# Attention on Trainium2: when a window's reciprocal is issued, and when its context is normalised

## The diff under test

The reciprocal of a window is no longer issued at that window's end but inside the next one: after the third chunk's mask in window 0 (for window 3 of the head before) and at step 2 of window 1 (for window 0), at step 0 of windows 2 and 3. The normalisation of window 3 of the head before moves from the end of window 0 to step 1 of window 1, and that of window 0 moves from step 7 to step 8 of window 1. Windows 2 and 3 keep their normalisation at step 7. The number of instructions is the same.

```diff
@@ -397,9 +397,19 @@
         ctx_done = []
         pending_norm = []
 
+        def emit_recip():
+            ent = pending_norm[-1]
+            (cp, wb, hh, ww, tok_lpv_last, _) = ent
+            lp = l_ps[wb]
+            tok_recip_bank[wb] = P.do(
+                "vector", (lambda v, lp=lp: v.reciprocal(recl[:, :], lp[0:1, :])),
+                waits=[tok_lpv_last, tok_bcast_copy], inc="ve")
+            ent[5] = tok_recip_bank[wb]
+
         def flush_norm():
             while pending_norm:
-                (lwb, cp, wb, hh, ww, tok_recip) = pending_norm.pop(0)
+                (cp, wb, hh, ww, tok_lpv_last, tok_recip) = pending_norm.pop(0)
+                assert tok_recip is not None
                 tok_bcmm = P.do("tensor", (lambda t: t.matmul(
                     bc_ps[:, :], ones_rf[0:1, 0:128], recl[:, :], start=True, stop=True)),
                     waits=[tok_recip, tok_bcast_copy, P.tok("ac")], inc="mm")
@@ -523,18 +533,25 @@
                         tok_lpv = P.do("tensor", lpv,
                                        waits=[tok_exp_bank[sb_i]] + extra, inc="mm")
                         tok_lpv_bank[sb_i] = tok_lpv
-                    if cc == (5 if w == 0 else 7) and pending_norm:
+                    if cc == 1 and w == 1 and len(pending_norm) >= 2:
                         tok_bcast_copy = flush_norm()
                         st.tok_bcast_copy = tok_bcast_copy
-                tok_recip_bank[wb] = P.do(
-                    "vector", (lambda v, lp=lp: v.reciprocal(recl[:, :], lp[0:1, :])),
-                    waits=[tok_lpv, tok_bcast_copy], inc="ve")
-                pending_norm.append((wb, cp, wb, h, w, tok_recip_bank[wb]))
+                    if cc == (2 if w <= 1 else 0) and len(pending_norm) == 1 \
+                            and pending_norm[-1][5] is None:
+                        emit_recip()
+                    if cc == (8 if w == 1 else 7) and w >= 1 and pending_norm \
+                            and pending_norm[0][5] is not None:
+                        tok_bcast_copy = flush_norm()
+                        st.tok_bcast_copy = tok_bcast_copy
+                pending_norm.append([cp, wb, h, w, tok_lpv, None])
                 if w == 0 and h + 1 < H:
                     emit_mhat_chain(h + 1)
             tok_qh_freed[hb] = P.tok("mm")
             st.tok_exp_done[hb] = P.tok("ac")
-        tok_bcast_copy = flush_norm()
+        while pending_norm:
+            if pending_norm[-1][5] is None:
+                emit_recip()
+            tok_bcast_copy = flush_norm()
         return ctx_done[-2:]
 
     def outproj_ln(tag, ctxspill_d, resid_d, w2_slice, bias_row, dest_writer,
```

## The program it belongs to

```python
...
qkv = jnp.einsum('bsd,ed->bse', x, Wqkv_w) + Wqkv_b
...
scores = jnp.einsum('bqhd,bkd->bhqk', q, k) * scale
scores = jnp.where(causal[None, None], scores, min_val)
attn = jax.nn.softmax(scores, axis=-1)
ctx = jnp.einsum('bhqk,bkd->bqhd', attn, v)
...
x = _layernorm(x + _L0_attn_ref(x, ...), axis=-1)     # block 1
x = _layernorm(x + _L0_ffn_ref(x, ...), axis=-1)      # block 2: x @ Wb, causal attention, @ Wp
```

## The kernel as it stood

| | before |
|---|---|
| time, median of two | 3756.53 us |
| profiled execution, its own time | 3725.82 us |
| its span, slowest core | 3724.3 us |
| spans of the 8 cores | 3670.0 to 3724.3 us |
| mean granted TensorE clock, slowest core | 0.854 |
| TensorE matmuls busy | 2789.5 us (75%) |
| ScalarE busy | 1040.0 us (28%) |
| VectorE busy | 987.5 us (27%) |
| reciprocals of `a1` (64 of 3340 ns) | 213.8 us |
| reciprocals of `a2` (64 of 3340 ns) | 213.8 us |

### One profiled run, no edit

How to read it: one execution, slowest core, us unless ns; L and a number is a source line. 1 busy time by engine, 2 the same in 40 slices (tenths; PEclk the granted TensorE clock), 3 DMA queues, 4 the chain that set the end, 5 groups by cost and what they waited for, 6 DMA issues and landing times.

```text
span 3724.3 us, 32357 instructions; the slowest of 8 cores (3670.0 to 3724.3 us)
## 1 busy us (share of the span) xinstructions
PE 2789.5 (75%) x10566; PEld 972.6 (26%) x10566; DVE 987.5 (27%) x1751; ACT 1040.0 (28%) x1850; POOL 109.5 (3%) x174
## 2 busy tenths in 40 slices
PE   1577754778777888982989777888777877788698
PEld 0223311112111223430434233333111211122243
DVE  0111122444444442331000000000444444444233
ACT  0000022445444442320111111111444544445121
POOL 1000000000000000000000000000000000000100
PEclk8788876788877889995999888999878887888799
DMA  9533275000000008988676667894200000000764
GB/s 147 104 77 75 65 125 94 22 22 22 16 22 22 22 12 192 220 222 108 151 166 171 145 138 147 180 204 140 57 22 22 22 16 22 22 22 12 157 196 147
DMA packets 516114, 348.70 MB, mean 94 GB/s; under 512 B 347760, under 2 KB 497264, under 8 KB 507760
## 3 DMA queue, kind: packets, MB, share of 16 engines
q10 hardware_dynamic: 174336, 167.78, 15.7%
q1 hardware_dynamic: 248672, 119.05, 13.3%
q0 software_dynamic: 92944, 59.79, 12.8%
HBM read 287.33 MB, written 75.50 MB: 97 GB/s over the span
## 4 chain that ended last, share of the span: by engine, by line
PE 62%; DMA 22%; DVE 6%; issue 5%; ACT 5%; SPq 1%; POOL 1%; DVEq 0%; ACTq 0%; POOLq 0%
PE proj_ps L833 10%; DMA vtok<-vstage 8%; PE proj_ps L301 7%; PE c1op_ps L599 6%; PE c2op_ps L599 6%; PE a2c_ps L519 5%; PE a2l_ps L516 5%; PE a1c_ps L519 5%; PE a1l_ps L516 5%; PE a2s_ps L490 3%; PE a1s_ps L490 3%; DMA x2t_win<-x2t_spill 3%; PE a2bc_ps L403 2%; PE a1bc_ps L403 2%; DMA xrows_bf<-x 2%
## 5 line engine op out<-in xcount | busy, mean ns | idle before, releaser
L833 PE MATMUL proj_ps<-x2t_win,wagrp 128*128 128x512 bf16 x3072 | 715.2, 397 | 221.4 <-DMA x2t_win<-x2t_spill 104.5
L499 ACT ACTIVATE a1ptile<-a1s_ps,a1mbias 128x512 bf16<-128x512 f32 (+3 forms) x640 | 384.9, 623 | 323.3 <-PE a1s_ps L490 318.1
L833 PEld LDWEIGHTS proj_ps<-x2t_win,wagrp 128*128 128x128 bf16 x3072 | 309.0, 101 | 627.6 <-issue 300.5
L499 ACT ACTIVATE a2ptile<-a2s_ps,a2mbias 128x512 bf16<-128x512 f32 (+3 forms) x640 | 384.8, 623 | 270.3 <-PE a2s_ps L490 265.1
L301 PE MATMUL proj_ps<-xT,wqT 128*128 128x512 bf16 x1152 | 291.6, 420 | 162.4 <-DMA wqT<-wqrows 101.4
L516 PE MATMUL a1l_ps<-a1ptile,ones_c 128*1 128x512 bf16 (+3 forms) x640 | 238.4, 372 | 123.8 <-DVE a1ptile L505 103.2
L516 PE MATMUL a2l_ps<-a2ptile,ones_c 128*1 128x512 bf16 (+3 forms) x640 | 237.7, 371 | 71.2 <-DVE a2ptile L505 50.5
L519 PE MATMUL a1c_ps<-a1ptile,vtok 128*128 128x512 bf16 (+3 forms) x640 | 246.3, 385 | 0.0
L519 PE MATMUL a2c_ps<-a2ptile,vtok 128*128 128x512 bf16 (+3 forms) x640 | 246.2, 385 | 0.0
L599 PE MATMUL c1op_ps<-outwT,c1ctx_win 128*128 128x512 bf16 x1024 | 234.0, 382 | 0.0
L490 PE MATMUL a1s_ps<-a1qh,kt 128*128 128x512 bf16 (+3 forms) x640 | 224.0, 385 | 0.4 <-ACT a1mbias L449 0.4
(11 more groups left out here) (134 smaller groups left out, 1705.3 us busy)
## 6 DMA issues: line engine op xcount, KB each, us to landing
x2t_win<-x2t_spill ACTq DMA_DIRECT2D x48, 2048.0 KB, 10.7
qf_spill<-qstage SPq DMA_DIRECT2D x128, 128.0 KB, 1.9
c1x_win<-x ACTq DMA_DIRECT2D x16, 1024.0 KB, 11.1
x_spill<-c1y_rows SPq DMA_DIRECT2D x16, 1024.0 KB, 11.1
c2x_win<-x_spill ACTq DMA_DIRECT2D x16, 1024.0 KB, 12.6
out<-c2y_rows SPq DMA_DIRECT2D x16, 1024.0 KB, 8.0
wagrp<-wa POOLq DMA_DIRECT2D x32, 480.0 KB, 19.4
wqrows<-wqkv POOLq DMA_DIRECT2D x18, 512.0 KB, 5.1
```

The lines of the kernel that those rows point to most:

```text
L499: s.activation(ptile[sb_i][:, 0:n], sp[:, (q0 - w * 512):(q0 - w * 512) + n], AF.Exp, bias=mbias[:, hb:hb + 1])),
L833: last = t.matmul(pst[:, :], wg[:, c * (GF * 128) + g_in * 128: c * (GF * 128) + (g_in + 1) * 128], x2t_win[wbx][:, c * SW2:(c + 1) * SW2] ...
```

## Forecast, written ahead of the run

TensorE sets the end in attention, stalled by VectorE's in-order queue. Per head 6.75 us saved, 4.65 and 0.5 us lost, net about 1.6 us; over 30 heads 48 us off 3756.5: 3708 us, range 3665 to 3748 us.

## Timing with the edit

Faster: a run takes 0.99% less time than it did.

The kernel after takes 3682.06 us (median of 18 runs) beside 3726.13 us for the kernel before in the same comparison (median of 17). The ratio is 0.9901, with a 95% interval of 0.9869 to 0.9933: faster by 1.0%, which is 37 us of 3726 us (25 to 49 us by the interval). The forecast was 48 us less. In some executions of either kernel the cores of one die ran at a lower granted clock and took some per cent longer; the medians include these, the ratios leave them out, and differences in us are taken from the ratios.

A forecast was written before the change was run, and what follows sets the result against it.

The forecast's parts named there:

- Window 0 stays as long as it was: Window 0: first mask's wait shrinks from 3.19 to about 1.1 us, but the reciprocal delays the fourth mask; end unchanged.
- The chain gains 6.75 us a head: Bias chain after window 0: broadcast, copy, product and reciprocal leave its front, 7.51 us become about 0.75 us.
- Window 1 loses 4.65 us up to its first value matmul: Window 1: broadcast, copy and product delay the first value matmul to about 6.2 us in, instead of 1.54 us.
- A longer stretch at the low clock: TensorE's clock in a head: an estimated further loss of 0.5 us.
- Net 1.6 us a head over 30 heads: Both attention blocks: gain at the chain less losses, 48 us in all, from 3756.5 to about 3708 us.
- The way to slower: Window 1: new gaps keep TensorE at 1.2 GHz, some 4 us a head; about 3785 us; over 2% slower: 0.03.
- The way to faster: Window 1: broadcast at the high clock gains 1 us more a head, time nears 3675 us; no separate chance given.

## Afterwards

### Why the prediction was right

The forecast was 48 us less, 3708 us from 3756.5 us, the median of two runs. Over 17 runs the kernel before takes 3726 us; measured were 37 us less (ratio 0.9901, interval 0.9869 to 0.9933), and the two attention blocks are 47.8 us shorter in the profile. The mechanism was right as well as the number: a large gain at the chain, and most of it given back in window 1.

**The main cause.** The gain is VectorE's in-order queue at the bias chain. Before, the chain's first copies stood behind window 0's 3.33 us reciprocal and window 3's copy and product, and TensorE stood still 5.44 us for them in every head but the last; after, the wait is 0.93 us. With window 0's reciprocal alone moved behind the chain the kernel took 3665.5 us, ratio 0.9795: that one move gains 76 us, twice the whole change. The page of the Trainium skill "TensorE: Matmul & The Clock Gate", in the section "Architectural detail: the array is 16× 32×32, not 1× 128×128", calls the queues of ScalarE and VectorE strict FIFO; by that rule a copy issued after a reciprocal starts after it, and the trace agrees. Before, the reciprocal that began at 1145.45 us took 3.33 us, and the chain's first copy came as it ended:

```profile
1148.72 0.27 DVE L423 COPY a1ksub<-kt 128x256 bf16<-128x256 bf16 x1
```

**Where the rest went.** Window 3's normalisation, moved into window 1, gives 4.4 us a head back. Its broadcast waits 1.08 us for the second exponential and takes 2.04 us, and the first value matmul of the window waits 1.27 us more for the product that frees its context bank: it starts 5.97 us after the window's first scores, 1.54 us before. With the normalisation back in window 0 and all else as changed the kernel took 3626.6 us, ratio 0.9749, 56 us less than with the whole change. With the normalisation issued ahead of window 1's scores instead, the first value matmul started 1.6 us earlier and a head was 1.8 us shorter (3687.2 us, ratio 0.9796 with a wide interval, 0.9711 to 0.9881).

The steps of the forecast, one by one (means over the 28 heads, 14 in each block, that have both the chain and the moved normalisation):

- Window 0 stays as long as it was: 6.95 us before and 6.50 us after in one head. The first mask's wait fell from 3.19 to 1.19 us as forecast (about 1.1 us), and a wait of 2.48 us for the fourth mask appeared, since the reciprocal stands ahead of it. With window 3's reciprocal put back at its window's end, the wait for the first mask was 3.19 us again and the ratio 0.9909, no different from the change's 0.9901. Right but for 0.45 us.
- The chain gains 6.75 us a head: measured 6.52 us in that head, and 6.66 us for window 0 and the chain in the mean. Right.
- Window 1 loses 4.65 us up to its first value matmul: measured 4.43 us. Right.
- A longer stretch at the low clock costs 0.5 us, an estimate that no row gave. The rest of window 1 is 1.04 us longer in the mean, and windows 2 and 3 are 0.46 us shorter: 0.58 us net. The size is right in part by luck, for the net hides a gain that the forecast did not name. Before, about every second head took 13.0 us and not 11.6 us for window 2, and in the head looked at TensorE ran at the low clock there for 3.3 us; after, none of the 28 takes over 12.2 us. It hides a small cost too: window 0's normalisation, one step later than before, makes the first value matmul of window 2 wait 0.85 us for its context bank (before, 0.60 us for an exponential), and window 2 takes 11.8 us where 11.6 us was the least before.
- Net 1.6 us a head over 30 heads: 1.65 us in the mean of the 28. The first head of each block gains about 3 us, having nothing to give back, and the last loses 2.5 us, having no chain; the two nearly cancel.
- The way to slower, a whole window 1 at the low clock, did not come: in the head shown the clock rose 5.25 us after the first value matmul and 3.13 us before window 2 began. Its price was summed wrongly: 4 us a head more over 30 heads is 120 us on top of 3708 us, about 3828 us and not 3785 us. The way to faster, a broadcast at the high clock, did not come either: it took 2.04 us.

What is open: the two blocks gain 47.8 us in the profiled executions, and the comparison gives 25 to 49 us. With window 0's reciprocal alone it was 89 us in the blocks of one core and 60 to 93 us in the comparison. Each fits, near the upper end; whether something outside attention gives a little back, no run looked at. Why about every second head met the low clock in window 2 before, and none after, is open too.

### What to carry to other kernels

When an engine with an in-order queue has one instruction several times longer than its others, list what stands behind it and which engine waits for that; here one move of a 3.3 us instruction past a chain of handovers between three engines was worth 2% (ratio 0.9795). Move the long instruction alone first: the normalisation that moved with it released a PSUM bank, and the deadline of such work is not its own result but the next user of the bank. A shorter wait at the head of a window was worth nothing here (0.03 us a head), because the same instruction then stood ahead of the window's last operand. And compare whole heads, several of them: before, heads of 53.5 and 52.2 us took turns, and one pair of heads alone would have put the gain at 2.4 us a head instead of 1.65 us.

### What was not expected of the hardware

In these rows the granted clock answers to gaps in no simple proportion. In the kernel after, TensorE stood still 1.19 us in window 0 and its next 512-column matmuls took 0.38 us (granted clock 1.00, 2.4 GHz). After 2.48 us more of standing still and the chain, 5.25 us of work without a gap ran at the low clock (0.50, 1.2 GHz; 0.58 us for such a matmul). Before, with a longer wait of 5.44 us in the chain, the low clock lasted only 1.94 us into the same work; there TensorE had had no gap since window 1's first scores, 1.54 us earlier, while after it had one of 1.27 us just ahead. The same wait can also be followed by either clock in one kernel: with window 3's reciprocal early again, the matmul after a 3.19 us wait took 0.38 us in a head of `a1` and 0.58 us in a head of `a2`. What decides this was not tried.
